# A hand-written order for the delta layer's front, and unread identity matmuls in TensorE's waits

### What is the reference?

```python
q = silu(x @ Wq).reshape(b, n, h, hd)
k = silu(x @ Wk).reshape(b, n, h, hd)
k = k * rsqrt(sum(k * k, -1, keepdims=True) + 1e-12)
v = (x @ Wv).reshape(b, n, h, hd)
beta = 2.0 * sigmoid(x @ Wbet)
a = sigmoid(x @ Wf)
def step(S, (qt, kt, vt, at, bt)):        # 64 times, one after the other
    Sd = at * S
    u = vt - einsum('bhk,bhkv->bhv', kt, Sd)
    Sn = Sd + bt * kt[..., None] * u
    return Sn, einsum('bhk,bhkv->bhv', qt, Sn)
```

### What does the change do?

Three things change. First, the tick lists of the delta front are replaced by orders written out for TensorE, ScalarE and SyncE's DMA queue: group 0 is projected tile by tile, keys of later groups come ahead of their queries and values, and the last group's values and queries are loaded by SyncE, while GpSimd turns its queries to time order. Second, the rate sums go to 128 partitions instead of 32 (four matmuls of 128 columns on 32 output partitions each in place of one of 512), and are stored and loaded by one DMA each per group instead of two. Third, `keep_warm` multiplies the 128x128 identity by itself into a bank that is not read then, at places in the first, middle and last stages and ahead of the front.

```diff
+def keep_warm(pe, out, ident, times):
+
+    for _ in range(times):
+        pe.matmul(out, ident, ident, start=True, stop=True, skip_group_check=True)
...
-                ticks([(0, later_half), (2, turn_out), (4, route_first), (0, turn_h), (2, project), (1, scores), (3, turn_xn),
-                       (0, queries_keys), (0, values), (0, next_half), (1, turn_p), (0, turn_qk), (3, route_last),
-                       (1, attend)])
+                def warm(bank, times):
+                    def step(t):
+                        keep_warm(pe, banks[:, bank, 0:P], ident[:, :], times.get(t, 0))
+                    return step
+
+                end = T - 1
+                ticks([(0, later_half), (2, warm(5, {end - 1: 3, end: 3})), (2, turn_out), (4, route_first), (0, turn_h),
+                       (2, warm(5, {end - 1: 2, end: 2})), (2, project), (1, scores), (3, warm(5, {end - 1: 2, end: 8})),
+                       (3, turn_xn), (0, queries_keys), (0, values), (0, next_half), (0, warm(7, {end: 5})),
+                       (1, warm(5, {end: 14})), (1, turn_p), (0, warm(7, {end: 3})), (0, turn_qk),
+                       (3, warm(5, {end - 1: 2, end: 2})), (3, route_last), (1, attend)])
...
-        def send_keys(g):
-            store_made(sp, g, 2)
-            store_made(sp, g, 3)
+        def store_pair(first, g):
+            store_made(sp, g, first)
+            store_made(sp, g, first + 1)
+
+        def store_rates(g):
             sp.wait_ge(sem("rate_made"), g + 1)
-            for kind in range(2):
-                sp.dma_start(rates[g, kind, :, :, :].rearrange("b h t -> h b t"),
-                             rate_made[kind * HEADS:(kind + 1) * HEADS, :].rearrange("h (b t) -> h b t", t=TOK)
-                             ).then_inc(sem("rate_stored"), 16)
-            load_chain(sp, g, "k", k)
-            sp.wait_ge(sem("rate_stored"), 32 * g + 32)
-            for kind in range(2):
-                sp.dma_start(rate[:, g, kind, :], rates[g, kind, :, :, :].rearrange("b h t -> (b h) t")
-                             ).then_inc(sem(f"rates{g}"), 16)
-
+            sp.dma_start(rates[g].rearrange("(b j) h n t -> (j h n) b t", b=2),
+                         rate_made[:, :].rearrange("p (b t) -> p b t", b=2)).then_inc(sem("rate_stored"), 16)
+
+        def load_rates(g):
+            sp.wait_ge(sem("rate_stored"), 16 * g + 16)
+            sp.dma_start(rate[:, g, :, :].rearrange("p n t -> p (n t)"),
+                         rates[g].rearrange("b h n t -> (b h) (n t)")).then_inc(sem(f"rates{g}"), 16)
+
+        queries, keys = 0, 2
         all_sent(sp)
         for t in range(YS):
             load_rows(t)
-        for t in range(T - YS):
+        for t in range(10):
             next_rows(t)
-        for g in range(CG):
-            send_keys(g)
+        store_pair(keys, 0); next_rows(10); next_rows(11); store_pair(queries, 0); store_rates(0)
+        load_chain(sp, 0, "k", k)
+        load_rates(0); store_pair(keys, 1); store_rates(1)
+        load_chain(sp, 1, "k", k)
+        load_rates(1); store_pair(keys, 2); store_rates(2); store_pair(queries, 1)
+        load_chain(sp, 2, "k", k)
+        load_rates(2); store_pair(keys, 3); store_rates(3); store_pair(queries, 2)
+        load_chain(sp, 3, "k", k)
+        load_rates(3); store_pair(queries, 3)
+        load_chain(sp, 3, "v", v)
+        load_chain(sp, 3, "q", q)
...
+        def turn_past_rates(t, g):
+            pe.wait_ge(sem("rate_made"), g + 1)
+            turn(t)
+
+        def project(m, g):
+            pe.wait_ge(sem("xT_copied"), NT * g + NT)
+            if g:
+                pe.wait_ge(sem(f"made{m}"), g)
+            for c in range(DC):
+                ins = pe.matmul(banks[:, 2 + m, :], w[:, c, m * P:(m + 1) * P], xT[g % 2][:, c, :],
+                                start=(c == 0), stop=(c == 1))
+            ins.then_inc(sem(f"sums{m}"), 1)
+
+        def project_tile(t):
+            at = slice(t * P, (t + 1) * P)
+            pe.wait_ge(sem("xT_copied"), t + 1)
+            for m in (2, 3, 4, 5, 0, 1):
                 for c in range(DC):
                     ins = pe.matmul(banks[:, 2 + m, at], w[:, c, m * P:(m + 1) * P], xT[0][:, c, at],
                                     start=(c == 0), stop=(c == 1), skip_group_check=True)
...
+        def rate_sums(g, copied):
+            pe.wait_ge(sem("xT_copied"), copied)
+            if g:
+                pe.wait_ge(sem("rate_made"), g)
             for c in range(DC):
-                ins = pe.matmul(rate_bank(), w_rate[:, c, :], xT[g % 2][:, c, :], start=(c == 0), stop=(c == 1))
+                images = xT[g % 2][:, c, :].rearrange("p (b j t) -> p j b t", b=2, j=NT)
+                for j in range(NT):
+                    rows = slice(2 * HEADS * j, 2 * HEADS * (j + 1))
+                    ins = pe.matmul(rate_bank()[rows, :].rearrange("p (b t) -> p b t", b=2), w_rate[:, c, :],
+                                    images[:, j, :, :], start=(c == 0), stop=(c == 1), skip_group_check=True)
...
-        ticks([(1, 1, T, turn), (3, 1, 1, first_half), (5, 4, CG, second_half(2)), (5, 4, CG, rate_sums),
-               (6, 4, CG, second_half(4)), (7, 4, CG, second_half(0))], T + 4)
+        keep_warm(pe, banks[:, 7, 0:P], ident[:, :], 42)
+        turn(0); turn(1); project_tile(0); turn(2); project_tile(1); turn(3); project_tile(2); turn(4)
+        project_tile(3); turn(5); turn(6); turn(7); rate_sums(0, 8); project(2, 1); project(3, 1); turn(8)
+        turn_past_rates(9, 0); project(4, 1); turn(10); project(5, 1); turn(11); rate_sums(1, 12); project(2, 2)
+        project(3, 2); turn(12); project(0, 1); project(1, 1); rate_sums(2, 12); project(4, 2); turn_past_rates(13, 2)
+        turn(14); project(5, 2); turn(15); project(2, 3); project(3, 3); rate_sums(3, 16); project(0, 2)
+        project(1, 2); project(4, 3); project(5, 3); project(0, 3); project(1, 3)
...
-        ticks([(0, 1, T, norm), (1, 1, T, copy_xT), (5, 4, CG, made_of(2, ACT.Silu)), (5, 4, CG, rates_of),
-               (6, 4, CG, made_of(4, ACT.Copy)), (7, 4, CG, made_of(0, ACT.Silu)), (9, 4, CG, square_keys),
-               (12, 4, CG, turn_queries)], T + 9)
+        norm(0); norm(1); copy_xT(0); norm(2); copy_xT(1); norm(3); copy_xT(2); norm(4); copy_xT(3); norm(5)
+        copy_xT(4); norm(6); keys(0); copy_xT(5); norm(7); copy_xT(6); copy_xT(7); values(0); rates_of(0); queries(0)
+        norm(8); norm(9); keys(1); copy_xT(8); copy_xT(9); norm(10); norm(11); copy_xT(10); norm(12); copy_xT(11)
+        values(1); rates_of(1); norm(13); norm(14); keys(2); square_keys(0); norm(15); copy_xT(12); rates_of(2)
+        queries(1); copy_xT(13); copy_xT(14); square_keys(1); copy_xT(15); values(2); turn_queries(0); keys(3)
+        square_keys(2); rates_of(3); queries(2); values(3); turn_queries(1); queries(3); square_keys(3)
+        turn_queries(2)
...
-        for g in range(CG):
-            if g:
-                scale_keys(g - 1)
-            load_chain(pool, g, "v", v)
-            load_chain(pool, g, "q", q)
-        scale_keys(CG - 1)
-        pool.wait_ge(sem("q_turned"), CG)
+        load_chain(pool, 0, "v", v)
+        load_chain(pool, 0, "q", q)
+        load_chain(pool, 1, "v", v)
+        scale_keys(0)
+        load_chain(pool, 1, "q", q)
+        scale_keys(1)
+        load_chain(pool, 2, "v", v)
+        scale_keys(2)
+        load_chain(pool, 2, "q", q)
+        scale_keys(3)
+        pool.wait_ge(sem(f"chain_q{CG - 1}"), 16)
+        pool.tensor_copy(qt[:, :, CG - 1, :].rearrange("p t d -> p d t"), q[:, CG - 1, :, :]
+                         ).then_inc(sem("last_turned"), 1)
+        pool.wait_ge(sem("last_turned"), 1)
+        pool.wait_ge(sem("q_turned"), CG - 1)
...
+                def warm(bank, times):
+                    def step(t):
+                        keep_warm(pe, banks[:, bank, 0:P], ident[:, :], times.get(t, 0))
+                    return step
+
+                end = T - 1
+                keep_warm(pe, banks[:, 0, 0:P], ident[:, :], 3)
+                ticks([(1, warm(0, {0: 5})), (1, turn_x1), (3, scores), (0, delta_out), (2, turn_x2), (1, receptance_key),
+                       (4, warm(6, {end: 11})), (4, turn_x3), (5, select_first), (4, warm(6, {end: 2})), (4, logit),
+                       (5, warm(6, {end: 3})), (5, select_last), (3, turn_p), (1, warm(0, {0: 6, 1: 4})), (1, key_value), (3, attend), (4, turn_perm),
                        (2, queries_keys), (3, turn_out), (2, values), (3, project)])
...
                 pe.wait_ge(sem("weights"), 16 * len(weights))
+                keep_warm(pe, banks[:, 0, 0:P], ident[:, :], 42)
                 ticks([(0, mix_back), (4, turn_y), (2, lam_logits), (1, turn_x)], 4)
```

(188 more changed lines are left out.)

### What did one profiled run look like?

One profiled execution on the slowest core, in us unless ns is written; L12 is line 12 of the kernel. 1 busy time (PEld: TensorE's weight loads), 2 busy tenths in 40 slices (PEclk: granted clock), 3 DMA queues, 4 the chain that ended last, 5 costly groups with the idle time before them and its releaser, 6 DMA issues. The chain is left out here.

```text
span 1377.2 us, 24939 instructions
## 1 busy us (share of the span) xinstructions
PE 1162.9 (84%) x9227; PEld 893.3 (65%) x9227; DVE 803.7 (58%) x1850; ACT 587.3 (43%) x1468; POOL 521.5 (38%) x565
## 2 busy tenths in 40 slices
PE   6999985699999999688689999994899999777854
PEld 4666663598999999543355656563677777655533
DVE  3666665321212121465899999994576776422886
ACT  2445542211121212155677777771244444334554
POOL 0111111232333323343688888882121222020657
PEclk9999996799999999899899999996899999878975
DMA  4111100799888887388000000002000040037601
GB/s 138 44 47 37 43 13 12 290 333 374 318 331 315 331 313 291 105 205 217 5 1 1 1 1 1 1 1 80 10 12 9 13 188 1 1 117 249 184 19 58
DMA packets 83353, 162.26 MB, mean 118 GB/s; under 512 B 44128, under 2 KB 62176, under 8 KB 77216
## 3 DMA queue, kind: packets, MB, share of 16 engines
q1 hardware_dynamic: 55536, 111.23, 23.6%
q0 software_dynamic: 10512, 45.10, 8.6%
q10 hardware_dynamic: 17184, 4.33, 1.5%
HBM read 134.28 MB, written 26.35 MB: 117 GB/s over the span
## 5 line engine op out<-in xcount | busy, mean ns | idle before, releaser
L922 PE MATMUL banks<-rowsT,w_up 128*128 128x128 f32 x1716 | 199.4, 276 | 0.0
L922 PEld LDWEIGHTS banks<-rowsT,w_up 128*128 128x128 f32 x1716 | 196.3, 193 | 0.1
L1431 PEld LDWEIGHTS banks<-ys,ident 128*128 128x128 f32 x1008 | 127.7, 191 | 99.8 <-POOL ys L1700 65.8
L1697 POOL TENSOR_TENSOR ys<-xT_d,q_by_time 128x1024 f32<-128x1024 f32 x63 | 149.2, 2368 | 42.6 <-ACT xT_d L1513 42.6
L1431 PE MATMUL banks<-ys,ident 128*128 128x64 f32 x1008 | 136.3, 291 | 21.8 <-POOL ys L1700 21.7
L1422 PE MATMUL banks<-made,ident 128*128 128x512 f32 x256 | 136.9, 617 | 14.5 <-DVE made L1645 14.4
L1542 ACT ACTIVATE banks<-banks,rate 128x256 f32<-128x256 f32 x256 | 104.0, 444 | 69.1 <-DVE made L1640 68.7
L936 PE MATMUL banks<-w_down,hT 128*128 128x256 f32 x468 | 107.5, 379 | 0.6 <-DVE res L1101 0.6
L1091 DVE TENSOR_TENSOR hT<-banks,silu 64x128 f32<-64x128 f32 x39 | 11.0, 283 | 165.6 <-ACT silu L979 165.6
L1643 DVE TENSOR_REDUCE banks<-made 128x32 f32<-128x544 f32 x128 | 93.2, 728 | 4.4
L864 POOL DMA_DIRECT2D w_down<-in_down_w x39 | 22.8, 585 | 186.5 <-PE banks L936 178.4
(11 more groups left out here) (313 smaller groups left out, 2350.5 us busy)
## 6 DMA issues: line engine op xcount, KB each, us to landing
w_up<-in_up_w SPq DMA_DIRECT2D x39, 1408.0 KB
w_down<-in_down_w POOLq DMA_DIRECT2D x39, 768.0 KB, 5.6
inter<-res_x SPq DMA_DIRECT2D x16, 512.0 KB, 3.1
back<-inter SPq DMA_DIRECT2D x15, 512.0 KB, 4.2
patches<-in_patches SPq DMA_DIRECT2D x16, 384.0 KB, 3.3
f<-in_f SPq DMA_DIRECT2D x6, 1024.0 KB, 10.7
ys<-token_rows SPq DMA_DIRECT2D x16, 256.0 KB, 2.8
xn_rows<-xn_all SPq DMA_DIRECT2D x16, 128.0 KB, 1.7
```

What stands on the lines that cost most here:

```text
L922: ins = pe.matmul(out[:, m * P:(m + 1) * P], w[:, c, m * P:(m + 1) * P], x[:, c, :], start=(c == 0), stop=(c == 1))
L1431: ins = pe.matmul(o_sum[t % 2], ident[:, :], products[t % 2][:, :, :, n], start=(n == 0), stop=(n == FOLDED - 1))
L1697: pool.tensor_tensor(qs[:, :, :, :], Sc[(t + 1) % 2][:, :, :, :], bcast(qt[:, t, :, :], 2, HD), ALU.mult).then_inc(sem("qs_made"), 1)
```

### What were the times without the change?

| | |
|---|---|
| median of 3 runs | 1377.79 us (1375.93 to 1379.68) |
| profiled execution | 1378.83 us, span 1377.2 us |
| granted TensorE clock, mean of the span | 0.925 of full speed |
| TensorE busy | 1162.9 us (84%), x9227 |
| VectorE / ScalarE / GpSimd busy | 803.7 / 587.3 / 521.5 us |
| DMA, mean over the span | 118 GB/s |

### What happened to the run time?

Run time went down by 1.6%.

The changed kernel takes 1356.3 us (median of 4 runs, 1348.93 to 1359.32) against 1378.7 us before: a ratio of 0.9835, with a 95% interval of 0.9803 to 0.9868. It is 22.4 us faster where 14 us were forecast. The profiled execution took 1355.1 us, with a span of 1353.5 us, a mean granted clock of 0.950 (0.925 before), and TensorE busy for 1179.8 us.

The account below looks back on a forecast made before the run. The front's last keys set its end, with DMA engines at 0.87 as the limit; elsewhere TensorE's lower clock costs time. 1377.8 - 8 (front) - 6 (identity matmuls) = 1363.8 us; predicted 1364 us, between 1355 and 1372 us.

Parts of the forecast that it names:

- the front gains by making the last keys earlier: Delta front: the tail behind the last group's keys, 22.8 us, stays nearly the same, so the gain is how much earlier they come.
- this is worth 8 us: Delta front: 8 us off, as DMA engines busy at 0.87 mid-front leave only holes at its beginning and end to fill.
- the identity matmuls give 6 us: Drains and fills: of 16.6 us TensorE loses to its lower clock, about 6 us counted as shortening the path.
- The 42 ahead of the last layers: Before the last layers: they fill a wait for the loads back and may overrun it by about a microsecond.
- The way to the other side: Front and waits: small packets no earlier, queries and values delayed, overrunning matmuls give back 2 us; about 1380 us; slower 0.02.

### Why was the prediction right in direction and range, and too small in its sum?

**The main cause.** The kernel is faster because the delta layer's front became 14.6 us shorter (73.3 us in place of 87.8 us, from the first gated add to the first of the 64 steps) and the middle stage 6.4 us (269.5 us in place of 275.9 us). In the front the written-out order and the cheaper rate sums make the last group's keys 15.6 us earlier; in the middle the identity matmuls raise TensorE's granted clock. With every identity matmul left out, the front still took 72.3 us and the kernel was 0.8% faster (ratio 0.9916); with the identity matmuls alone in the kernel before, the front took 87.8 us, unchanged, the middle stage 269.0 us in place of 275.9 us, and the kernel was 0.5% faster (0.9950). The two parts are separate and add up to about the whole, 1.34% of 1.65%; what is missing is within the intervals. The forecast was 14 us and the measured gain 22.4 us; 1356.3 us lies 1.3 us inside the lower end of the stated range.

**That the front gains by making the last keys earlier: right.** The prediction said that store, load, square, norm and scale behind the last keys stay nearly the same, so that the front gains what these keys gain. They were evicted 63.3 us after the first gated add before (635.4 us in the trace) and 47.7 us after it with the change, 15.6 us earlier, and the chain from there to the first step stayed nearly as long, 24.6 us before and 25.6 us after. The prediction took the eviction at 637.1 us for the first of these keys; it is that of their second half, 1.7 us after the first, and that changes nothing in the argument. It had the second group's keys begin some 10 us earlier on TensorE; measured from the first gated add they began 6.4 us earlier (22.2 us in place of 28.6 us), and the last group's keys 17.3 us earlier (44.0 us in place of 61.3 us). Of the 17.3 us, 10.9 us lie between the two, where TensorE runs on, the last keys stand ahead of the third group's queries, and the rate sums are shorter.

**That this is worth 8 us: the step that failed, a term mis-sized by 6.6 us.** It was sized by a DMA share of 0.87 in the middle of the front, taken as nearly full. Over the whole front the share was 0.74 of 91 us, and with the change 0.83 of 77 us, by the windows of before and after (stretch; busy of PE, PEld, DVE, ACT and POOL; clock; DMA share; GB/s):

```profile
569.00:660.00 91.00, 62.63 (x176) 30.50 (x176) 54.44 (x149) 42.90 (x71) 37.13 (x47) 0.88 0.74 191
```

```profile
566.00:643.00 77.00, 62.90 (x330) 38.66 (x328) 55.13 (x149) 38.27 (x70) 37.09 (x46) 0.94 0.83 226
```

That is 67.3 and 63.9 us of transfers: nearly the same work, with 24 us unfilled before and 13 us after. In windows of 10 us the share was 0.72 to 0.96 from 599 to 649 us before, and 1.03, 1.08 and 1.12 from 606 to 636 us after. The transfers that the prediction named do act in the new front: with the last keys 2.9 us later on TensorE the front grew by 1.0 us only, as their stores landed at nearly the same time, and the last keys' load took 5.6 to 7.9 us from issue to landing in the six profiles of the new order, against 4.2 and 4.3 us in the two of the old one. They are not its only limit. With the old rate sums put back the front grew by 3.8 us. With the queries' stores issued by ScalarE again the last keys' load landed 0.6 us earlier, and the front was 1.4 us longer all the same, since ScalarE came to square the keys 1.7 us after the landing. The prediction took the place of this limit from one 20 us window at 0.87, and not from the busy time of the whole front.

**The rate sums were not in the sum.** Four matmuls of 128 columns on four groups of 32 output partitions took 0.64 us a group, one of 512 columns on 32 partitions 1.90 us. With the old form and its DMAs put back into the changed kernel the front took 77.1 us, 3.8 us more. It was in the diff and has a price of its own, which the prediction's 8 us did not name; if the two parts add up, the other 10.7 us of the front's 14.6 us are the order's. The Trainium skill, "TensorE: Matmul & The Clock Gate", section "Why this matters for your kernels", says that matmuls with fewer than 128 output partitions run at the same time when each writes its own group of 32 PSUM partitions, and gives 2.38 times for three of 512 columns. The trace agrees: the same 512 columns as four matmuls of 128, each on its own 32 partitions, took 0.64 us in place of 1.90 us, 3.0 times.

**What of the order it is stays partly open.** The place of the last keys ahead of the third group's queries on TensorE explains 1.0 us where it was swapped in the finished order, and who issues the queries' stores 1.4 us. From 600 to 620 us TensorE was busy for 19.5 of 20 us with the new order, against 17.2 us in the same window of before. That the rest of the gain is the sum of many holes closed is read from the traces and was not shown by a run.

**That the identity matmuls give 6 us: right in size, wrong in where it lies.** It was taken as somewhat over a third of 16.6 us that TensorE loses to the lower of its two clock levels, spread over the stages' borders. That share was a guess, and that it came close is in part luck. Put alone into the kernel before, they gave 0.5%, 3.7 to 10.2 us; in the new order the medians without and with them are 1365.7 and 1356.3 us, 9.4 us apart. Most of it lies in the middle stage: with the identity matmuls left only there the kernel took 1354.9 us (0.9839), the same as with all (0.9835) within 4.8 us. At the middle's beginning a chain of dependent matmuls ran for 2.05, 2.01 and 1.91 us at a granted clock of 0.51, nearly all of it at the 1.2 GHz level, after TensorE had been idle for 13.3 us ahead of the stage. With the identity matmuls in the waits it ran for 1.10, 1.16 and 1.03 us at a granted clock of 1.00, which is 2.4 GHz. The Trainium skill, "TensorE: Matmul & The Clock Gate", section "Why this matters for your kernels", says to let no idle gaps open between bursts of matmuls, since throughput falls behind them. The trace agrees: the same three took 1.7 to 1.9 times as long behind the idle time. The middle took 275.9 and 275.0 us in the two profiles without identity matmuls and 266.2 to 272.3 us in the six with them; by its first attention scores the changed kernel was 3.4 us ahead of the one without (24.7 and 28.1 us after the stage's start). The first stage's drain did gain, 29.2 to 29.8 us becoming 26.2 to 26.6 us, but no gain of the whole kernel could be tied to it: the expert stage behind it scatters by 4 us. The 42 identity matmuls ahead of the front gained nothing: with the old order it took 87.8 us with and without them, and with the new one it was 1.0 us shorter in both profiles without them (72.3 us). The 42 ahead of the last layers overran the wait by 1.4 us, where the prediction had feared about one; the last layers behind it took 104.2 to 106.9 us with them and 106.2 to 106.9 us without, so part of it may have come back.

**The way to the other side** (transfers that come no earlier, and matmuls that overrun) did not happen, but both its parts exist: the transfers take longer each in the new front, and the blocks of 42 cost about a microsecond where they stand.

### What carries over to other kernels?

Size what a resource can still give from its busy time over the whole stage, not from the share of one busy window: 0.87 in the middle left 24 of 91 us unfilled, and the new order left 13 of 77 us. Put clock-keeping matmuls only where dependent matmuls follow on the chain that ends the stage, and fewer than fill the wait; where the stage's length does not follow TensorE's clock they give nothing (the front: 87.8 us at a clock of 0.50 and of 0.87 in its first 10 us), and an overrun costs. An engine that carries out a fixed list can hold up what has already arrived: look for the landing of a load and for the first use of it apart from each other. When a diff changes the shape of an operation beside the order, price it by itself.

### What did the runs show of the hardware that was not expected?

The DMA share of a window can stand above one: it was 1.03, 1.08 and 1.12 in three windows of 10 us of the changed front. With the engines that full, the last keys' load of 512 KB took 5.6 to 7.9 us from issue to landing over six profiles, against 4.2 and 4.3 us in the two with the old order. The store of 256 KB ahead of it took 4.3 us in one kernel and 7.5 us in another.

The first 20 us, in which no kernel was changed, had a mean granted clock of 0.84 in two of the eight profiles, and the part before the drain took 208.2 and 207.4 us in them; the clock was 1.00 in the other six, which took 205.4 to 206.3 us. So 1 to 3 us of a difference between two single profiles can come with the start alone.
